# Routed feed-forward: GpSimd's row transfers limited to two in flight, and a shorter planned time for them

### What does this kernel compute?

```python
def _L0_ffn_ref(x, gate_w, w1, w2, shared_w1, shared_w2):
    H, I, E, TOP_K = (256, 176, 16, 6)
    ...
    shared_out = _silu_and_mul(xf @ shared_w1.T) @ shared_w2.T
    logits = xf @ gate_w.T
    probs = jax.nn.softmax(logits.astype(jnp.float32), axis=-1)
    routing_weights, selected = jax.lax.top_k(probs, TOP_K)
    ...
    gate_up = jnp.einsum('th,eoh->teo', xf, w1)
    act = _silu_and_mul(gate_up)
    moe_out = jnp.einsum('te,tei,ehi->th', combine, act, w2)
    return (moe_out + shared_out).reshape(B, S, Hd)
...
x = x + _L0_attn_a_ref(_layernorm(x, axis=-1), ...)
x = x + _L0_ffn_ref(_layernorm(x, axis=-1), ...)
x = x + _L0_attn_b_ref(_layernorm(x, axis=-1), ...)
x = x + _L0_ffn_ref(_layernorm(x, axis=-1), ...)
```

### What was edited?

Ahead of each indirect transfer GpSimd now waits until the transfer before the previous one has landed, so at most two are in flight; the 128 x 128 addition that stood behind each transfer, and its tile, are gone. So that the landing of one transfer can be told from that of the next, even and odd transfers count on semaphores of their own, and all who wait for the rows wait for both. The planner now takes 3.85 turns for six transfers where it took 4.3.

```diff
             if units and units[0][0] <= pool_t:
                 _, what, q, b = units.pop(0)
                 pool.append((what, q, b))
-                pool_t += 4.3
+                pool_t += 3.85
...
                 gathers.pop(0)
                 pool.append((what, q, b))
-                pool_t += 4.3
+                pool_t += 3.85
...
-        s_rows = [sem(f"f_rows{i}") for i in range(4)]
-        s_sc = [sem(f"f_sc{g}") for g in range(len(GROUPS))]
-        SCATTERED = [16 * TOPK * B * len(tiles) for tiles in GROUPS]
+        s_rows = [[sem(f"f_rows{i}_{k}") for k in range(2)] for i in range(4)]
+        s_sc = [[sem(f"f_sc{g}_{k}") for k in range(2)] for g in range(len(GROUPS))]
+
+        def scattered(engine, g):
+
+            for k in range(2):
+                engine.wait_ge(s_sc[g][k], 16 * TOPK // 2 * B * len(GROUPS[g]))
...
-            def space():
-
-                spaces[0] += 1
-                if spaces[0] > 1:
-                    pool.wait_ge(s["space"], spaces[0] - 1)
-                pool.tensor_tensor(spaced[:], ident[:], ident[:], ALU.add).then_inc(s["space"], 1)
+            flown = []
+
+            def two_in_flight(signal, value):
+
+                if len(flown) >= 2:
+                    pool.wait_ge(*flown[-2])
+                flown.append((signal, value))
...
                 for k in range(TOPK):
+                    two_in_flight(s_sc[g][k % 2], 16 * (TOPK // 2 * local(q, b) + k // 2 + 1))
                     at = idx[:, g % 3, local(q, b), k:k + 1]
                     pool.indirect_dma_start(xs[g % 3][0:NBK[g] * P, :], bass.IndirectOffsetOnAxis(at, 0), xn(q)[:, b, :],
-                                            None).then_inc(s_sc[g], 16)
-                    space()
+                                            None).then_inc(s_sc[g][k % 2], 16)
...
                 for k in range(TOPK):
+                    two_in_flight(s_rows[j % 4][k % 2], 16 * (TOPK // 2 * (j // 4) + k // 2 + 1))
                     at = idx[:, g % 3, local(q, b), k:k + 1]
                     pool.indirect_dma_start(rowset(q, b)[:, k, :], None, ys[g % 3][0:NBK[g] * P, :],
-                                            bass.IndirectOffsetOnAxis(at, 0)).then_inc(s_rows[j % 4], 16)
-                    space()
+                                            bass.IndirectOffsetOnAxis(at, 0)).then_inc(s_rows[j % 4][k % 2], 16)
```

More of the change, by code:

```diff
@@ L1061, in feed_forward @@
         pad = sb("f_pad", [P, 1])
-        spaced = sb("spaced", [P, P])
         warm = sb("warm", [P, 2])
@@ L1114, in feed_forward @@
         names = """const made wh wl taps_in taps_a taps_v taps_d taps_p stat eps root xn lgc sm ex mask rank idx tb tab
-                   t x g sg m a ah al d y link sum1 lags conv silu sum3 more zero minus norm space""".split()
+                   t x g sg m a ah al d y link sum1 lags conv silu sum3 more zero minus norm""".split()
         s = {n: sem("f_" + n) for n in names}
@@ L1185, in block_rows @@
                 if i == 0:
-                    sp.wait_ge(s_sc[g], SCATTERED[g])
+                    scattered(sp, g)
                 if r >= NXI:
@@ L1304, in root @@
                 pool.tensor_tensor(minus, minus, r, ALU.mult).then_inc(s["root"], 1)
-            spaces = [0]
-            def space():
-                spaces[0] += 1
-                if spaces[0] > 1:
-                    pool.wait_ge(s["space"], spaces[0] - 1)
-                pool.tensor_tensor(spaced[:], ident[:], ident[:], ALU.add).then_inc(s["space"], 1)
+            flown = []
[3 more added lines that the diff above has]
+                flown.append((signal, value))
             def scatter(q, b):
@@ L1332, in gather @@
                         for i in (1, 2):
-                            pool.wait_ge(s_sc[i], SCATTERED[i])
+                            scattered(pool, i)
                 if j >= 4:
@@ L1407, in norm @@
                         for p in [p for p in (*range(4), *range(NT, q + NT)) if p % 5 == (q + NT) % 5][-1:]:
-                            act.wait_ge(s_sc[GROUP[p]], SCATTERED[GROUP[p]])
+                            scattered(act, GROUP[p])
                             act.wait_ge(s["t"], XIX(S_LAST[p]) + 1)
@@ L1624, in add_rows @@
                         dve.wait_ge(s_ysh[q % 2], 16 * (q // 2 + 1))
-                    dve.wait_ge(s_rows[j % 4], 16 * TOPK * (j // 4 + 1))
+                    for k in range(2):
+                        dve.wait_ge(s_rows[j % 4][k], 16 * TOPK // 2 * (j // 4 + 1))
                 if part == 3:
```

### What does the profiler show before the change?

One profiled execution on the slowest core, in us unless ns is written; L12 is line 12 of the kernel. 1 busy time (PEld: TensorE's weight loads), 2 busy tenths in 40 slices (PEclk: granted clock), 3 DMA queues, 4 the chain that ended last, 5 costly groups with the idle time before them and its releaser, 6 DMA issues.

```text
span 2183.9 us, 44148 instructions
## 1 busy us (share of the span) xinstructions
PE 1991.9 (91%) x11870; PEld 1395.1 (64%) x11870; DVE 1419.2 (65%) x3810; ACT 1226.2 (56%) x3036; POOL 1454.2 (67%) x2052
## 2 busy tenths in 40 slices
PE   5888999899885999999999999999999499999995
PEld 4444544544334777777777776777777377777774
DVE  4767788787875776444675787647775164666656
ACT  2565676676754565555566565645656255555542
POOL 1434455454662888888730887888778588858757
PEclk8797898899986999999999999999999799999998
DMA  4296678655606545666654666536656356767633
GB/s 114 37 242 132 194 213 192 157 121 95 119 11 174 178 154 196 203 202 198 190 165 146 192 201 198 182 121 186 196 179 203 112 183 197 223 213 212 194 94 100
DMA packets 262467, 361.47 MB, mean 166 GB/s; under 512 B 51552, under 2 KB 226976, under 8 KB 261536
## 3 DMA queue, kind: packets, MB, share of 16 engines
q1 hardware_dynamic: 224608, 256.35, 41.8%
q0 software_dynamic: 36864, 100.71, 14.4%
q10 hardware_dynamic: 768, 1.57, 0.5%
HBM read 209.34 MB, written 180.22 MB: 178 GB/s over the span
## 4 chain that ended last, share of the span: by engine, by line
PE 53%; POOL 7%; DVE 4%; issue 3%; ACT 1%; DMA 1%; DVEq 0%; SPq 0%; ACTq 0%; POOLq 0%
PE ffn_psum L1761 28%; PE ffn_psum L1790 14%; PE ffn_psum L1770 5%; PE ffn_psum L1729 5%; POOL xs L1323 2%; POOL rows L1338 2%; POOL spaced L1313 2%; PE ffn_psum L1742 0%; DVE ysh_sb L1634 0%; DVE al L1534 0%; DMA xin<-xs 0%; DVE acc L1634 0%; DVE ac L1529 0%; PE ffn_psum L1806 0%; ACT xn L1411 0%
## 5 line engine op out<-in xcount | busy, mean ns | idle before, releaser
L1761 PE MATMUL ffn_psum<-w,xt 128*128 (+1 forms) x2152 | 740.4, 467 | 14.6 <-issue 14.1
L1338 POOL DMA_INDIRECT rows<-ys,idx x384 | 376.4, 980 | 157.7 <-DMA ys<-yo 95.6
L1761 PEld LDWEIGHTS ffn_psum<-w,xt 128*128 128x128 f32 x2152 | 369.2, 192 | 147.7 <-issue 34.5
L1790 PE MATMUL ffn_psum<-wd,ah 128*128 (+1 forms) x1806 | 447.2, 316 | 7.4 <-DVE al L1534 6.1
L1364 ACT ACTIVATE sg<-ffn_psum 128x176 f32<-128x176 f32 x602 | 191.1, 317 | 457.3 <-PE ffn_psum L1761 342.8
L1534 DVE TENSOR_TENSOR al<-ffn_psum,ah 128x256 fp32r<-128x256 f32 x602 | 254.3, 422 | 220.1 <-ACT ah L1371 131.6
L470 DVE TENSOR_TENSOR a<-a 128x1024 f32<-128x1024 f32 (+2 forms) x304 | 328.6, 1105 | 101.1 <-ACT a L366 100.5
L366 ACT ACTIVATE a<-attn_psum 128x1024 f32<-128x1024 f32 (+1 forms) x320 | 290.6, 942 | 127.4 <-PE attn_psum L690 126.8
L1313 POOL TENSOR_TENSOR spaced<-f_ident 128x128 f32<-128x128 f32 x768 | 334.1, 435 | 18.8
L1323 POOL DMA_INDIRECT xs<-xn,idx x288 | 293.0, 1017 | 80.4 <-issue 46.9
L1790 PEld LDWEIGHTS ffn_psum<-wd,ah 128*128 128x128 f32 x1806 | 302.0, 191 | 29.0 <-issue 11.7
(11 more groups left out here) (193 smaller groups left out, 2675.3 us busy)
## 6 DMA issues: line engine op xcount, KB each, us to landing
xin<-xs SPq DMA_DIRECT2D x474, 128.0 KB
ys<-yo SPq DMA_DIRECT2D x474, 128.0 KB
acc<-x SPq DMA_DIRECT2D x24, 512.0 KB
qt<-by_head SPq DMA_DIRECT2D x42, 256.0 KB, 8.7
kt<-by_head SPq DMA_DIRECT2D x42, 256.0 KB, 8.8
xs<-x SPq DMA_DIRECT2D x3, 2944.0 KB, 20.1
by_head<-sq SPq DMA_DIRECT2D x14, 512.0 KB, 5.4
by_head<-cs SPq DMA_DIRECT2D x14, 512.0 KB, 6.8
```

What stands on the lines that cost most here:

```text
L1338: pool.indirect_dma_start(rowset(q, b)[:, k, :], None, ys[g % 3][0:NBK[g] * P, :], bass.IndirectOffsetOnAxis(at, 0)).then_inc(s_rows[j % 4 ...
L1761: last = pe.matmul(GU(n)[:, 0:wide], x[:, k * P:(k + 1) * P], of(k), start=k == 0, stop=k == KE - 1)
L1790: last = pe.matmul(Y(m), a[:, part * P:part * P + P], of(i), start=opens and j == 0, stop=closes(n) and j == len(terms) - 1, skip_group_ch ...
```

### What were the times without the change?

| what | value |
|---|---|
| time, median of 3 runs (lowest to highest) | 2186.51 us (2183.97 to 2187.57) |
| the profiled execution: its span | 2183.9 us |
| PE busy | 1991.9 us (91%) |
| DVE busy | 1419.2 us (65%) |
| ACT busy | 1226.2 us (56%) |
| POOL busy | 1454.2 us (67%) |
| scatters (L1323) | 288 + 96 transfers |
| gathers (L1338) | 384 transfers |
| additions between them (L1313) | 768, 334.1 us |
| PE / POOL busy, 850 to 1050 us | 200.00 / 173.91 us |
| PE / POOL busy, 1730 to 2100 us | 360.01 / 270.34 us |

### What happened to the run time?

Change in run time: +5.2%.

The kernel takes 2301.93 us after the change (median of 4 runs, 2287.75 to 2307.38), against 2186.68 us (4 runs, 2183.97 to 2187.57): a ratio of 1.0522, 95% interval 1.0487 to 1.0556. It became slower by 115 us. The profiled execution spans 2301.7 us.

A forecast was written before the change was run, and what follows sets the result against it. TensorE was taken to bound most of the feed-forward part, except GpSimd's chain at the last scatters and gathers. Savings of 16 and 6 us made 22, less 5 for wrong guesses: 2170 us, range 2156 to 2190.

The forecast's parts named there:

- a pair takes one such latency: about 1.21 us for a scatter, 1.38 for a gather, perhaps 0.05 more for waking: GpSimd's transfers: with two in flight, a pair takes one landing time, 2.41 us (scatter) or 2.75 us (gather).
- 16 us at the last scatters: Stretch from 1640 to 1730 us: 48 scatters, each about 0.33 us faster, save about 16 us.
- 6 us at the last gathers: Last 84 us: 48 gathers, each about 0.12 us faster, save about 6 us; TensorE's late work ends early enough.
- The 5 us taken off "for places where it guesses wrong": All along the kernel: the 3.85-turn plan reorders items, so 5 us come off the saving for its wrong guesses.
- the strongest way to the other side: Queued ys stores and xin loads delay landings to 3.5 us or more; TensorE waits for blocks: 2200 us; slower 0.16.
- faster transfers are worth something: At the last scatters and gathers faster transfers save 22 us; elsewhere they pay only through an earlier start of last scatters.
- the 30 us of idle time that the prediction had counted at the last scatters: From 1640 to 1730 us TensorE is busy 60.01 of 90 us; its 30 us idle exceed the 16 us scatter saving.

### Why was the prediction wrong?

The prediction was 2170 us, in a range of 2156 to 2190, and faster with a chance of 0.76; measured were 2301.93 us against 2186.68.

**The main cause.** The planner counts 8.5 us for six transfers (3.85 turns of 2.22 us), while with two in flight six gathers take 11.1 us. So VectorE reaches the sums of gathered rows before the rows have landed, and since each engine works in a fixed order, it holds up TensorE: VectorE's wait for rows rose from 8.8 to 139.9 us, TensorE's wait for VectorE from 6.1 to 108.0 us. With the limit kept and the plan set to 5.0 turns, near what the gathers take, the kernel took 2201.64 us, and TensorE's wait for VectorE was 3.2 us: the 100 us less than after the change are what the too short plan had cost. Some 17 us were left against the kernel before (2184.82 us in the same series). How they divide between the slower transfers and the longer plan is not shown.

**The step that failed: "a pair takes one such latency: about 1.21 us for a scatter, 1.38 for a gather, perhaps 0.05 more for waking".** This set the pace of two in flight at half of one landing. The latency was read from the last transfer of each series in the kernel before, 2.41 and 2.75 us, and taken for all. The last one has nothing behind it, and these are nearly the shortest times that occur: over the run after the change a gather lands after 2.6 us at least, 3.0 us in the median and 6.1 us at most. From a landing to the start of the transfer that waited for it there were 0.26 or 0.27 us, not 0.1 for a pair. Even the quick pair is thus longer (1.32 us for a scatter), and a late transfer stops GpSimd, which cannot catch up, as the quick ones already run at the limit's pace. The mean distance became 1.84 us for gathers and 1.71 for scatters, where the additions had given 1.65 and 1.68. Nothing was saved that could be passed on.

The Trainium skill, page "DMA: Bandwidth & Descriptors", section "Anatomy of one DMA — SWDGE (gpsimd) path", gives a fixed part of about 2.0 us for such a transfer, nearly constant, and the bytes at 436 GB/s; for 128 KB that is an estimate of 2.3 us. The trace agrees for the quickest scatters (2.4 us) and not for most others: the median gather took 3.0 us and the slowest 6.1, and these measured times set the pace.

**The savings counted, 16 us at the last scatters, where TensorE waits for the block behind them, and 6 us at the last gathers,** were not won by faster transfers. The scatters that held TensorE in the stretch before 1719 us were also miscounted: they are a group of three tiles, 72 transfers and not 48. They took 125.5 us from the first start to the last before (1593.3 to 1718.8) and 128.4 us after (1662.8 to 1791.2). TensorE's wait behind them did fall, from 28.9 to 18.4 us, but with the shorter plan alone and the additions kept it fell as well, to 16.2 us. The 48 gathers at the end took 75.4 us from the first start to the last before (2098.1 to 2173.5) and 79.1 us after (2210.9 to 2290.0): 3.7 us lost, not 6 won.

**The 5 us taken off "for places where it guesses wrong"**, meant for the shorter plan, named the right risk at a small fraction of its price: the shorter plan alone, with the additions kept, cost 26 us, and with the slower transfers far more. What the prediction named as the strongest way to the other side was right in part: GpSimd falls behind a plan made for a shorter time, and TensorE waits. But it was given a chance of 0.16 and 2200 us, it was tied to landings of 3.5 us and more, and TensorE was to wait for blocks of scattered rows. That wait fell, from 29.1 to 18.7 us; TensorE waited for VectorE instead. One late set of rows cost TensorE 30.23 us at one place, as the plan had put VectorE's sum ahead of VectorE's work for TensorE.

**That faster transfers are worth something** held. With three in flight and the same plan of 3.85 turns the kernel took 2130.84 us, 54 us less than before the change, more than the 30 us of idle time that the prediction had counted at the last scatters. Most transfers then start every 1.25 us, VectorE's wait for rows is 7.0 us, and TensorE's wait behind the last scatters falls from 28.9 to 4.7 us. What was wrong is that a limit of two gives such transfers.

**What stays open.** With three in flight the pace and the plan both differ from the kernel before, and the additions are gone, with which VectorE's busy time in the feed-forward part fell from 931 to 895 us; the 54 us are not divided between these. What makes single transfers land after 4 to 6 us was not isolated.

### What carries over to other kernels?

A limit on transfers in flight sets the pace by the mean latency under load plus the time to wake, divided by the limit: with two in flight the gathers landed after 3.2 us in the mean, which with 0.26 us to wake makes an estimate of 1.73 us, and 1.84 us was measured, pauses included. So read the whole spread of landings, not one landing at a quiet end, and choose the limit so that the issuing engine, not the landing, sets the pace. In a pipeline with an order fixed ahead, a cost in the planner is a promise: change it only to what the trace measures, since an engine that waits in line for late data also holds back the work behind it. Two small errors of the same sign, in the plan and in the pace, cost far more together than apart: two in flight alone cost 36 us, the shorter plan alone 26 us, both 115 us.

### What did the runs show of the hardware?

A third transfer in flight made the others only a little later: gathers landed after 3.0 us in the median with two and 3.4 us with three. With three in flight, an indirect transfer whose wait had long been met still started 0.30 us after the one before it ended, and with an instruction of 0.95 us the pace was 1.25 us; no two gathers started closer than 1.24 us in any of these kernels.

The additions between the transfers cost VectorE time as well: its sum of gathered rows into `ysh_sb` took 0.57 us in the mean in the kernel before and 0.58 us with the shorter plan alone, both with the additions on GpSimd, and 0.48 us in each kernel without them.

Standing still also cost clock. After the change the granted clock was 1.00 from 702 to 1028 us, which is 2.4 GHz; from 1031 to 1060 us, while TensorE stood for 30.23 us and then began again, it was 0.50, which is 1.2 GHz, and from 1061 to 1105 us 1.00 again. Matmuls of one line and size took 0.41 us right after the idling, where they had taken 0.28 us shortly before. Over the feed-forward part the mean granted clock went from 0.97 to 0.94, a mix of these two levels, with 30 us more of busy TensorE for the same work.
